# One copy for q and k, half as many mask products, and a new order of the pieces in a slot, in a six-layer local-attention kernel

### Which function is being tuned?

```python
def attn_layer(x, Wqkv, qs, ksc, Wo):            # 16 heads of 64, window 32
    q, k, v = split(x @ Wqkv)
    q = l2norm(q) * qs;  k = l2norm(k) * ksc
    q = q * cos * scale + rotate_half(q) * sin * scale
    k = k * cos / scale + rotate_half(k) * sin / scale
    sim = einsum('bhwie,bhwje->bhwij', bq, bk2) * 8     # own and previous window
    attn = softmax(where(mask, -max, sim))
    return einsum('bhwij,bhwje->bhwie', attn, bv2) @ Wo

def ffn_layer(x, g, b, W1, b1, W2, b2):
    a, gate = split((layernorm(x) * g + b) @ W1 + b1)
    return a * gelu(gate) @ W2 + b2

for i in range(6):
    x = attn_layer(shift_tokens(x), ...) + x
    x = ffn_layer(shift_tokens(x), ...) + x
```

### What was edited?

For whole tiles ScalarE now takes q and k out of the accumulator with one copy of 128x512, into one tensor that holds both; q's ring grows from 2 to 3. A mask product writes both halves of a block at once, 128 columns for 64, so a unit has 8 for 16. q's part of the rotation is summed after the sum of squares. Every engine's loop has its pieces in another order: on VectorE the floor of the squares comes after the maximum, the normalization and the subtraction; on GpSimd k's sum comes ahead of the power; on TensorE the output sums follow the product with v; on ScalarE the copy of q and k comes before the gelus. The sums, the rounding, the splits and the tables lie in other slots. The rest of GpSimd's pieces are the same operations in functions of their own.

```diff
-LATE_SUMS = (0, 2, 4)
+LATE_SUMS = (1, 0, 3, 0, 3)
-RAW_RING, V_RING, ROT_RING, NORM_RING, Q_RING, ... = (3, 4, 3, 2, 2, ...
+RAW_RING, V_RING, ROT_RING, NORM_RING, Q_RING, ... = (3, 4, 3, 2, 3, ...
 def sum_slot(g):
-    return g.first + g.units - 1 + OT_LAG + (2 if g.sums % SUMS in LATE_SUMS and g.sums < len(SUMMED) - 1 else 0)
+    return g.first + g.units - 1 + OT_LAG + (LATE_SUMS[g.sums % SUMS] if g.sums < len(SUMMED) - 1 else 0)
-        q_sb = sb("q_sb", [P, Q_RING, 2, P])
-        k_sb = sb("k_sb", [P, QUADS, 2, K_RING * WIN])
+        qk_sb = sb("qk_sb", [P, QUADS + 1, 2, K_RING * WIN])
+        k_sb = qk_sb[:, 0:QUADS]
-        ROUND_SLOTS = (4, 5, 6, 8, 10, 12, 14, 15)
-        SPLIT_SLOTS = (6, 6, 7, 10, 12, 14, 16, 17)
-        TABLE_SLOTS = (7, 9, 10, 12, 13, 14, 17)
+        ROUND_SLOTS = (4, 5, 6, 7, 11, 12, 16, 18)
+        SPLIT_SLOTS = (4, 6, 10, 10, 11, 12, 18, 18)
+        TABLE_SLOTS = (6, 9, 10, 12, 13, 14, 16)
+        def q_of(u):
+            at = u % Q_RING * P
+            return qk_sb[:, QUADS, :, at:at + P]
...
# VectorE
+            def sum_q(u):
+                ...
                 dve.wait_ge(qcos_done, u + 1)
-                dve.tensor_tensor(cos_sin[:, 0, 0], heads[:, 0], cos_sin[:, 1, 0], ALU.add).then_inc(qsum_done, 1)
+                dve.tensor_tensor(cos_sin[:, 0, 0], q, cos_sin[:, 1, 0], ALU.add).then_inc(qsum_done, 1)
             for n in range(SLOTS):
-                if (u := unit(n, 1)) is not None:
-                    floor_squares(u)
                 invert_sums, find_max, normalize_out, subtract_max
+                make_table
-                stats(f)
+                parts_of_stats(f)
+                join_stats(f)
+                floor_squares(u)
+                add_eps(f)
                 rotate(u)
                 sum_squares(u)
+                sum_q(u)
+                gated(f, 0)
                 shift_of(f)
-                gated(f, 0)
                 gated(f, 1), gated(f, 2), residual, write_y
-                make_table
# GpSimd, order in a slot
-                power of floored; rest of the cast; sum of k; power for the layernorm; scaling of q and k; weight splits
+                rest of the cast; sum of k; weight splits; power for the layernorm; power of floored; scaling of q and k
# ScalarE
-                act.activation(q_sb[:, u % Q_RING], qkT[:, 0:2], ACT.Copy)
                 if g.whole:
-                    act.activation(k_sb[:, j, :, here], qkT[:, 2:4], ACT.Copy).then_inc(qk_kept, 1)
+                    k = k_sb[:, j, :, key_at(g.block):key_at(g.block) + P]
+                    places = bass.AP(tensor=k.tensor, offset=k.offset,
+                                     ap=[k.ap[0], [q_of(u).offset - k.offset, 2], k.ap[1], k.ap[2]])
+                    act.activation(places, QT_PS.rearrange("p (s c k) -> p s c k", s=2, c=2)[:, ::-1],
+                                   ACT.Copy).then_inc(qk_kept, 1)
# ScalarE, order in a slot
-                keep_pT, keep_v, keep_oT, gelu 2, exponentials, scale_normal, take_squares, gelu 0, gelu 1, normalize, keep_qk, cast_window, round_weights
+                round_weights, keep_pT, keep_v, gelu 2, keep_oT, exponentials, scale_normal, cast_window, take_squares, keep_qk, gelu 0, gelu 1, normalize
# TensorE
+                for w, (block, _) in enumerate(quarters):
+                    for g in range(2):
+                        rows = slice(GK * g, GK * (g + 1))
+                        pe.matmul(SO_PS[g][w * WIN:(w + 1) * WIN, 0:2 * GK].rearrange("p (c k) -> p c k", c=2), one_hot[rows],
+                                  masks[rows, block][:, None, :].broadcast_to([GK, 2, GK]), start=True, stop=False)
+                pe.wait_ge(qk_kept, u + 1)
                 for c in range(2):
-                    for w, (block, _) in enumerate(quarters):
-                        for g in range(2):
-                            rows = slice(GK * g, GK * (g + 1))
-                            pe.matmul(block_ps(g, c, w), one_hot[rows], masks[rows, block], start=True, stop=False)
-                    if c == 0:
-                        pe.wait_ge(qk_kept, u + 1)
# TensorE, order in a slot
-                free_scores, score, sum_units, to_features, attend, project, transpose_qk, up
+                to_features, free_scores, score, attend, sum_units, project, transpose_qk, up
```

More of the change, by code:

```diff
@@ L94 @@
 RAW_RING, V_RING, ROT_RING, NORM_RING, Q_RING, SCORE_RING, PROB_RING, PT_RING, O_RING, OT_RING = (
-    3, 4, 3, 2, 2, 2, 2, 2, 2, 2 * QUADS)
+    3, 4, 3, 2, 3, 2, 2, 2, 2, 2 * QUADS)
 STORE_TURNS = 2
@@ L654, in _, with parts_of_stats @@
             first_window()
-            def stats(f):
+            def parts_of_stats(f):
                 _, _, part = chunk_columns(f)
@@ L662, in stats, with join_stats @@
                 last.then_inc(fstat_done, 1)
+            def join_stats(f):
+                _, _, part = chunk_columns(f)
+                tiles, n = len(part), part[0][1]
                 dve.wait_ge(fstat_done, f + 1)
@@ L666, in stats, with add_eps @@
                 last.then_inc(faggr_done, 1)
+            def add_eps(f):
+                _, _, part = chunk_columns(f)
+                tiles, n = len(part), part[0][1]
                 dve.wait_ge(faggr_done, f + 1)
@@ L772, in rotate @@
                                   tab[:, 0, 0, None, :].broadcast_to([P, QH, DH]), ALU.mult).then_inc(qcos_done, 1)
+            def sum_q(u):
+                cos_sin = rot[:, u % ROT_RING].rearrange("p c (s h) d -> p c s h d", s=2)
+                q = QK_PS[u % 2].rearrange("p (s h d) -> p s h d", s=2, h=QH)[:, 0]
                 dve.wait_ge(qcos_done, u + 1)
-                dve.tensor_tensor(cos_sin[:, 0, 0], heads[:, 0], cos_sin[:, 1, 0], ALU.add).then_inc(qsum_done, 1)
+                dve.tensor_tensor(cos_sin[:, 0, 0], q, cos_sin[:, 1, 0], ALU.add).then_inc(qsum_done, 1)
             def sum_squares(u):
@@ L798, in _ @@
                     subtract_max(u)
+                if n < UNITS:
+                    l, m = in_layer(n)
+                    if l + 1 < DEPTH and m in TABLE_SLOTS:
+                        make_table(l + 1, TABLE_SLOTS.index(m))
                 if (f := chunk(n, 1)) is not None:
-                    stats(f)
+                    parts_of_stats(f)
+                if (f := chunk(n, 1)) is not None:
+                    join_stats(f)
+                if (u := unit(n, 1)) is not None:
+                    floor_squares(u)
+                if (f := chunk(n, 1)) is not None:
+                    add_eps(f)
                 if result(n, "stats") == 0:
@@ L806, in _ @@
                     sum_squares(u)
+                if (u := unit(n, 0)) is not None:
+                    sum_q(u)
+                if (f := chunk(n, 3)) is not None:
+                    gated(f, 0)
                 if (f := chunk(n, 1)) is not None:
@@ L821, in _ @@
                     result_sum(0)
[L822 to L825, removed]
                 if (c := result(n, "stats")) is not None and c > 0:
@@ L864, in _, with norm_power, rest_of_cast, sum_k @@
             ln_pow(("x1", 0), LOCAL[0:1])
+            def norm_power(u):
+                pool.wait_ge(floor_done, u + 1)
+                wait(pool, scaled_done, u - NORM_RING + 1)
+                pool.tensor_tensor(rnorm[:, u % NORM_RING, :], floored[:, u % ROT_RING], half_neg[:, 0:2 * QH],
+                                   ALU.pow).then_inc(rnorm_done, 1)
+            def rest_of_cast(g):
+                i = cast_of(g)
+                columns, _ = group_columns(g)
+                pool.wait_ge(xw_high, i + 1)
+                pool.tensor_tensor(xw[:, i % 2, 1], X[:, columns], xw[:, i % 2, 0], ALU.subtract).then_inc(xw_ready, 1)
+            def sum_k(u):
+                k_cos, k_sin = (rot[:, u % ROT_RING, part, QH:2 * QH, :] for part in range(2))
+                pool.wait_ge(rot_done, u + 1)
+                pool.tensor_tensor(k_cos, k_cos, k_sin, ALU.add).then_inc(ksum_done, 1)
+            def scale_power(f):
+                _, _, part = chunk_columns(f)
+                tiles, rows = len(part), part[0][1]
+                pool.wait_ge(eps_done, f + 1)
+                pool.tensor_tensor(frs[0:rows, 0:tiles], fvar[0:rows, 0:tiles], half_neg[0:rows, 0:tiles],
+                                   ALU.pow).then_inc(frs_done, 1)
+            def scale_qk(u):
+                pool.wait_ge(rnorm_done, u + 1)
+                pool.wait_ge(ksum_done, u + 1)
+                pool.wait_ge(qsum_done, u + 1)
+                pool.tensor_tensor(rot[:, u % ROT_RING, 0], rot[:, u % ROT_RING, 0],
+                                   rnorm[:, u % NORM_RING, :, None].broadcast_to([P, 2 * QH, DH]),
+                                   ALU.mult).then_inc(scaled_done, 1)
             for n in range(SLOTS):
@@ L868, in _ @@
                     ln_pow((calls[n], 1), LOCAL[1:2])
+                if (g := rest_cast_in(n)) is not None:
+                    rest_of_cast(g)
```

(45 more changed lines are left out.)

### What does the profiler show before the change?

One profiled execution on the slowest core, in us unless ns is written; L12 is line 12 of the kernel. 1 busy time (PEld: TensorE's weight loads), 2 busy tenths in 40 slices (PEclk: granted clock), 3 DMA queues, 4 the chain that ended last, 5 costly groups with the idle time before them and its releaser, 6 DMA issues.

```text
span 631.8 us, 29788 instructions; the slowest of 8 cores (620.5 to 631.8 us)
## 1 busy us (share of the span) xinstructions
PE 563.4 (89%) x11864; PEld 427.9 (68%) x11864; DVE 525.2 (83%) x1552; ACT 385.6 (61%) x1049; POOL 452.5 (72%) x462
## 2 busy tenths in 40 slices
PE   6645889999998999998999998999999999999974
PEld 5413667677786667776677786677776677786653
DVE  3677888988897998898989899989998888988644
ACT  1322654856784856675757676758676658758541
POOL 1319988878786878787777888778888777877501
PEclk9867889999999999999999999999998999999996
DMA  6905555436543436554546654455554343332400
GB/s 190 237 17 68 120 113 123 105 82 116 145 120 98 115 88 128 136 127 98 124 87 120 146 131 110 94 104 112 138 144 114 75 91 95 82 102 79 98 12 11
DMA packets 72527, 67.84 MB, mean 107 GB/s; under 512 B 5608, under 2 KB 55240, under 8 KB 72264
## 3 DMA queue, kind: packets, MB, share of 16 engines
q1 hardware_dynamic: 72392, 65.95, 45.2%
HBM read 50.17 MB, written 15.75 MB: 104 GB/s over the span
## 4 chain that ended last, share of the span: by engine, by line
PE 67%; DVE 14%; issue 7%; ACT 1%; POOL 0%; DVEq 0%; POOLq 0%; ACTq 0%
PE bank L1356 9%; PE bank L1157 9%; PE bank L1312 7%; PE bank L1325 6%; PE bank L1196 6%; PE bank L1274 6%; PE bank L1336 5%; PE bank L1166 5%; PE bank L1254 4%; PE bank L1265 3%; PE bank L1306 3%; PE bank L1217 3%; DVE rot_memory L765 2%; DVE sumsq L779 2%; DVE o_sb L746 2%
## 5 line engine op out<-in xcount | busy, mean ns | idle before, releaser
L878 POOL TENSOR_TENSOR rnorm<-floored,half_neg 128x8 f32<-128x8 f32 x115 | 188.7, 1641 | 88.5 <-DVE floored L784 87.2
L1022 ACT ACTIVATE square<-bank 128x512 f32<-128x512 f32 x115 | 68.1, 592 | 162.2 <-PE bank L1157 151.3
L898 POOL TENSOR_TENSOR rot_memory<-rot_memory,rnorm 128x512 f32<-128x512 f32 x115 | 120.0, 1043 | 13.4 <-issue 0.4
L765 DVE TENSOR_TENSOR rot_memory<-bank,tables 128x512 f32<-128x512 f32 x115 | 78.9, 686 | 19.8 <-ACT square L1022 12.9
L1157 PE MATMUL bank<-wqk_hi,xw 128*128 128x512 f32 x192 | 88.4, 460 | 7.1 <-DVE rot_memory L774 3.5
L888 POOL TENSOR_TENSOR rot_memory<-rot_memory 128x256 f32<-128x256 f32 x115 | 83.9, 729 | 0.0
L1312 PE MATMUL bank<-k_sb,q_sb 64*32 64x64 f32 x3680 | 80.2, 238 | 0.7 <-issue 0.5
L1274 PEld LDWEIGHTS bank<-ident,rot_memory 128*128 128x128 f32 x460 | 56.8, 143 | 31.8 <-issue 11.9
L779 DVE TENSOR_REDUCE sumsq<-square 128x8 f32<-128x512 f32 x115 | 77.7, 676 | 0.0
L1274 PE MATMUL bank<-ident,rot_memory 128*128 128x128 f32 x460 | 72.0, 280 | 1.6 <-POOL rot_memory L898 1.6
L1336 PE MATMUL bank<-ident,o_sb 128*128 128x128 f32 x230 | 46.9, 286 | 25.8 <-DVE o_sb L746 19.2
(11 more groups left out here) (124 smaller groups left out, 1260.2 us busy)
## 6 DMA issues: line engine op xcount, KB each, us to landing
vs_memory<-v_by_token SPq DMA_DIRECT2D x96, 260.0 KB, 4.3
v_by_token<-raw SPq DMA_DIRECT2D x230, 65.0 KB
wqk<-in_Wqk SPq DMA_DIRECT2D x24, 256.0 KB, 5.7
vs_memory<-v_by_token SPq DMA_DIRECT2D x38, 130.0 KB, 3.3
wv<-in_Wv SPq DMA_DIRECT2D x6, 512.0 KB, 6.5
wo<-in_Wo SPq DMA_DIRECT2D x6, 512.0 KB, 6.8
w<-in_W SPq DMA_DIRECT2D x6, 341.0 KB, 4.8
w<-in_W SPq DMA_DIRECT2D x6, 192.0 KB, 4.6
```

The source lines that it names most:

```text
L765: dve.tensor_tensor(halves(cos_sin[:, 1]), halves(heads)[:, :, :, ::-1], halves(tab[:, :, 1, None, :].broadcast_to([P, 2, QH, DH])), ALU.m ...
L878: pool.tensor_tensor(rnorm[:, u % NORM_RING, :], floored[:, r], half_neg[:, 0:2 * QH], ALU.pow).then_inc(rnorm_done, 1)
L898: pool.tensor_tensor(rot[:, r, 0], rot[:, r, 0], rnorm[:, u % NORM_RING, :, None].broadcast_to([P, 2 * QH, DH]), ALU.mult).then_inc(scaled ...
```

### How long did it take before?

| | before |
|---|---|
| median of 3 runs | 631.14 us |
| profiled execution | 633.74 us |
| its span, slowest core | 631.8 us |
| TensorE busy (matmul) | 563.4 us, 89% |
| TensorE weight loads | 427.9 us, 68% |
| VectorE busy | 525.2 us, 83% |
| ScalarE busy | 385.6 us, 61% |
| GpSimd busy | 452.5 us, 72% |
| chain that ended last | PE 67%, DVE 14%, issue 7% |

### Faster or slower?

Change in run time: -3.8%.

The changed kernel took 607.25 us (median of 4 runs, 604.13 to 609.13), the kernel before 630.96 us in the same comparison (628.39 to 633.19). The ratio is 0.9621, with a 95% interval of 0.9566 to 0.9675: 3.8% faster, 24 us. The granted TensorE clock is the same in both (dies at 0.965 and 0.961 before, 0.961 and 0.962 after), so it explains nothing. In some executions of any of these kernels the cores of one die show a lower granted clock and the time is longer; ratios here leave such runs out, medians keep them, and so the two can differ by a few us.

A forecast was written before the change was run, and what follows sets the result against it. TensorE, busy 89%, was taken to bound the layers, with VectorE close behind at 83%. From 631 us, 5 for masks and 6 for the wait came off and 1 for later sums went on: 621 us, 8 times in 10 between 610 and 632.

The forecast's parts named there:

- Off the path: ScalarE: one ACT copy in place of two shortens an engine 61% busy and not on the path; worth nothing.
- The masks: TensorE's front: dropping eight of 16 mask products saves about 0.04 us a slot, 5 us over 115 units; nothing if columns pace.
- VectorE out of the way: VectorE before its normalized output: floor and tables moved away, sums and tables in less colliding slots; third of TensorE's wait, 6 us.
- Sums behind the product with v: TensorE's slot: sums after the attention product make VectorE's addition into Y wait longer; a loss of 1 us.
- One copy for q and k: ScalarE: one copy in place of two, on an engine 61% busy and off the path; nothing.
- new slots: Sums and tables placed in slots that collide less; counted within the 6 us won from TensorE's wait for normalized output.
- The way to the slow side: GpSimd's power starts over 1 us later, scaled q and k come late; 0.1 us per slot, 642 us; slower: 0.11.

### Why was the prediction wrong?

The prediction was 621 us, between 610 and 632, with 0.74 for faster. Faster was right; 607.25 us lies below the range, and the gain was 24 us where 10 were forecast.

The main cause of the measured gain: TensorE (89% busy) and VectorE (83%) paced the kernel in turn, and the change shortened the path of both. Put in one after the other, and measured each time against the kernel before (632 to 633 us beside these runs), its parts gave: TensorE's two edits, eight masks ahead of all scores and the new order, 1.1% or 7 us (627.26 us); ScalarE's and GpSimd's orders, the one copy and the new slots on top, 11 us (613.14 us); VectorE's order last, 6 us (607.25 us). The uncertainty of each is 3 to 4 us. Which of ScalarE's and GpSimd's edits earned the 11 us stays open.

The step that failed at large: everything on ScalarE and GpSimd was put at nothing. "Off the path" was read from ScalarE's 61%, and GpSimd's order was looked at only as a way to lose. That term measured 11 us, most of the 14 us that the forecast lacks on this way of adding up. Taken in the other order, all but TensorE's edits gave 1.7% or 11 us (623.25 us, forecast at 6), and TensorE's edits on top 13 us (forecast at 4), and there the masks are the term that was too small.

That the two ways differ is the second thing the forecast lacked: it added terms for each engine as if the other stood still. TensorE's edits were worth 7 us on the old kernel and 13 on the new one, a difference of 6 us with an uncertainty of about 5. The traces agree: on the old kernel 12.4 of TensorE's 19.0 us of saved busy time turned into a longer wait for VectorE's normalized output (19.2 to 31.6 us); with the other engines' edits in place it was 11.5 of 24.6 us (5.9 to 17.4).

Step by step:

- **The masks, forecast at 0.04 us a unit, 5 us.** TensorE's front was named as the place, the size was too small. The start distances in one slot were taken as the price; the stretch from the first mask to the product with v shrank by 0.11 us a unit in the medians (0.51 to 0.40). With the masks alone the old kernel took 627.47 us for 632.86, a gain of 1.3% or 8 us, 4 to 12 by its interval, which does not exclude the forecast's 5; on top of the other engines' changes they were worth 12 us, with an uncertainty of about 3. And the number of products was the wrong thing to count: 16 masks, all ahead of the scores, already cut 9.6 of the 11.5 us of TensorE's busy time. So most of the cost went with masks standing between the scores. Whether it is the change between bf16 and fp32, or the accumulation flags and the wait for q and k that moved along, no run here shows.
- **VectorE out of the way, a third of a 19 us wait, 6 us.** The size looks right, partly by luck, as the reason was half of it: the 6 us were meant for the new slots too, and these gave nothing. Putting VectorE's old order back into the new kernel cost 5.9 us (613.14 us), with the wait for the output at 27.7 us for 17.4. From the kernel before to the one after the wait itself stayed, 19.2 to 17.4 us, since TensorE came quicker too. Moving the floor and the tables off the path was seen. Not seen was that the new order makes VectorE itself faster: q's sum starts 0.46 us behind the product that it needs and independent operations 0.33 us apart; the floor right behind its input costs 0.12 us in the same way. A slot without feed-forward work shrinks from 3.65 to 3.32 us, and VectorE's busy time from 521.3 to 508.5 us with unchanged instructions. The diff said "sum of squares ahead of q's sum", and the prediction gave it no price.
- **Sums behind the product with v, a loss of 1 us.** The direction was right on the old kernel, and the size too small: that order alone took 638.81 us for 632.86, and 0.65% more by the ratio, 4 us. A gain was missed too. From the first mask to the sums it took 0.66 us, where to the product with v it took 0.51, and the sums with what followed 1.98 us where they took 1.81 ahead of a projection. Two changes between products on 64x32 pieces of the array and products on all of it fall away, about 0.3 us. In the new kernel the order cut 10.0 us of busy time and gave 7.9 back as waiting: 609.03 us without it, 607.25 with it, which can't be told apart. The Trainium skill, "TensorEngine Tiling (Array Packing)", section Key Properties, says that changing the tiling mode drains TensorE. The traces agree, with 0.15 us on the way out of the small pieces (0.66 - 0.51) and 0.17 on the way back (1.98 - 1.81).
- **One copy for q and k, nothing; new slots, part of the 6 us.** The slots are worth nothing that can be measured: with all the old ones back the kernel took 608.38 us. From TensorE's edits alone (627.26 us) to the kernel that lacks only VectorE's new order (613.14 us) there are 14 us in the medians, 11 by the ratios, that lie in ScalarE's and GpSimd's orders and the copy; the copy's share stays open. The traces name candidates: VectorE's waits for ScalarE's squares fell from 8.1 to 3.3 us between these two kernels and those for its gelus from 9.0 to 1.3 us, together 12.5 us, and VectorE's layernorm shift shrank from 236 to 150 ns in the mean of 18. This is argued, not shown. With ScalarE's old order and its two copies alone put back the kernel took 646.55 us, with GpSimd waiting 55.9 us for ScalarE's rounded weights and 29.8 us for its cast; it is no measure of the share.
- **The way to the slow side, GpSimd late with q and k (642 us).** It did not come. GpSimd's wait for the floor fell from 87.2 to 19.7 us. The sum of k and the splits now stand ahead of it, and so does the power for the layernorm, whose own wait for the variance grew from 20.7 to 60.1 us; both waits together fell by 28.1 us. TensorE waited 0.9 us for the scaled values, for 1.6 before.

The range was too narrow for a change that touches every engine of a pipeline with two near-critical ones: its faster end left 21 us of gain for a change that made 24.

### What carries over to other kernels?

Where two engines are both nearly busy throughout (here 89 and 83%), price a change to each with the other both as it is and already quicker; TensorE's edits were worth 7 us alone and 13 once the other engines' were in. An engine that is 61% busy can still be what a near-critical one waits for (VectorE waited 8.1 and 9.0 us for ScalarE's squares and gelus with TensorE alone quicker): price its order too, and not only its load. On an engine that runs back to back, read the distance of starts and not the length: a pair in which the second needs the first costs 0.12 us more than two independent operations, and another operation put between them took that away here. Keep products on pieces of one size together on TensorE, and bf16 masks out from between fp32 products, and undo orders of coupled engines together when testing, or the experiment measures their quarrel.

### What did the runs show of the hardware?

- VectorE: operations on 128x256 fp32, each 0.42 us long, start 0.33 us apart when independent and 0.46 us apart when the second waits for the first's semaphore. Of a semaphore after each of eight VectorE copies the Trainium skill, "VectorE: DVE Perf Modes", section The DRAIN you can't avoid, says that it costs nothing extra. Here every operation signals one, and the operation that also waits for the one just ahead starts 0.13 us later; for such a wait the measurement decides.
- TensorE: 16 bf16 mask products among 32 fp32 records took 0.51 us up to the next product, the same 16 ahead of them 0.44, eight of double width ahead of them 0.40 (medians; with the place, the start and stop flags and the wait for q and k changed too).
- TensorE: an excursion from 64x32 pieces to the whole array and back cost about 0.3 us beyond the products in it (0.15 and 0.17).
- GpSimd works its pieces off in order: with an early piece that waits for another engine's late one (55.9 us for the rounded weights), the scaling of q and k behind it came late too (TensorE waited 19.0 us for it, for 0.9), and the kernel took 39 us longer.
